# Another order of transposes, splits and squares between the attention stage and unit 8, and one wide select for two

**Trace summary.** The page is one execution under the profiler, slowest core; times in us unless marked ns, Lnnn a source line. Parts: engine busy times, 40 slices in busy tenths (PEclk is TensorE's granted clock), DMA queues, the critical chain, the costliest instruction groups (busy, mean ns, idle before and its releaser), DMA issues.

```text
span 234.0 us, 3167 instructions; the slowest of 8 cores (230.5 to 234.0 us)
## 1 busy us (share of the span) xinstructions
PE 194.0 (83%) x1121; PEld 111.9 (48%) x1121; DVE 202.1 (86%) x313; ACT 137.1 (59%) x134; POOL 162.3 (69%) x149
## 2 busy tenths in 40 slices
PE   0004879999999999967995699999999978997984
PEld 0004545455444545645883489645545524453441
DVE  3999999589998999994999954979999999999941
ACT  8438696997968845755326435575648255345230
POOL 8494199937765966697799069899397975979000
PEclk9999999999999999997999799999999999999999
DMA  4999999799999000000001000100001010010111
GB/s 75 304 342 326 346 270 246 224 307 301 328 347 314 24 1 0 3 0 3 0 0 46 1 0 3 45 26 19 4 0 45 0 48 1 0 45 0 48 45 45
DMA packets 13507, 24.45 MB, mean 105 GB/s; under 512 B 2736, under 2 KB 3760, under 8 KB 12976
## 3 DMA queue, kind: packets, MB, share of 16 engines
q1 hardware_dynamic: 13488, 24.19, 32.5%
HBM read 22.09 MB, written 2.10 MB: 103 GB/s over the span
## 4 chain that ended last, share of the span: by engine, by line
PE 52%; DVE 26%; issue 9%; ACT 7%; DMA 2%; POOL 2%; SPq 0%; DVEq 0%; ACTq 0%; POOLq 0%
PE acc L954 23%; DVE leaf L705 15%; DVE st L735 4%; PE tp L878 4%; PE acc L966 4%; PE acc L968 3%; PE acc L967 3%; ACT area L509 3%; DMA qw<-planes 2%; DVE mk L684 2%; PE acc L984 2%; PE acc L986 2%; PE acc L985 2%; PE tp L903 2%; PE tp L885 2%
## 5 line engine op out<-in xcount | busy, mean ns | idle before, releaser
L337 POOL TENSOR_SCALAR leaf<-b,lutd,lut 128x1024 f32<-128x1024 uint8 x113 | 134.0, 1195 | 36.3 <-DVE leaf L705 24.6
L705 DVE COPY_PREDICATED leaf<-mk,leaf 128x1024 f32<-128x1024 uint8 (+1 forms) x119 | 143.1, 1244 | 9.1 <-POOL leaf L337 5.8
L954 PE MATMUL acc<-area,q_area 128*128 128x512 f16 x256 | 60.8, 382 | 0.6 <-ACT area L459 0.5
L954 PEld LDWEIGHTS acc<-area,q_area 128*128 128x128 f16 x256 | 25.0, 98 | 29.5 <-ACT area L459 1.0
L459 ACT ACTIVATE area<-area,par,der 128x2048 uint8<-128x2048 f32 x16 | 33.3, 2090 | 4.1 <-DMA area<-ctx 4.0
L475 ACT ACTIVATE area<-tp 128x1024 f16<-128x1024 f32 (+1 forms) x9 | 8.4, 929 | 30.4 <-PE tp L878 30.4
L984 PE MATMUL acc<-area 128*128 128x512 f16 x64 | 24.3, 379 | 0.7 <-ACT area L479 0.7
L986 PE MATMUL acc<-area 128*128 128x512 f16 x64 | 24.3, 379 | 0.0
L985 PE MATMUL acc<-area 128*128 128x512 f16 x64 | 24.3, 379 | 0.0
L878 PE MATMUL tp<-ident,leaf 128*128 128x128 f32 x128 | 17.0, 274 | 4.9 <-DVE leaf L705 4.0
L966 PE MATMUL acc<-area,wT_lower 128*128 128x256 f16 x64 | 19.0, 296 | 2.5 <-ACT area L509 2.5
(11 more groups left out here) (119 smaller groups left out, 259.7 us busy)
## 6 DMA issues: line engine op xcount, KB each, us to landing
area<-ctx SPq DMA_DIRECT2D x16, 1024.0 KB, 11.1
xs<-x SPq DMA_DIRECT2D x4, 1024.0 KB, 13.4
out<-q_area SPq DMA_DIRECT2D x8, 256.0 KB, 2.0
qw<-planes SPq DMA_DIRECT2D x4, 256.0 KB, 7.4
lut<-lut SPq DMA_DIRECT2D x1, 64.0 KB, 3.8
par<-par SPq DMA_DIRECT2D x1, 3.0 KB, 3.0
bia<-bias SPq DMA_DIRECT2D x1, 4.0 KB, 14.2
```

Source lines behind the costliest of these rows:

```text
L337: G.tensor_scalar(leaf[:, i] if i else first_leaf(n), b0_bytes(n), lutd[:, n // 2, i:i + 1], lut[:, n // 2, 2 * i:2 * i + 1], ALU.mult, AL ...
L705: V.copy_predicated(L[dst][:, part], mk_bytes[:, bit - 1, part], L[src][:, part]).then_inc(selected, 1)
L954: last = T.matmul(bank(c, t), q1T[:, t, k], q2[:, c % 2, k], start=k == 0, stop=k == KT - 1)
```

**Starting point.**

| what | value |
|---|---|
| median of 3 runs | 235.6 us (234.49 to 235.68) |
| the profiled execution's own time | 235.99 us |
| its span, slowest core | 234.0 us |
| spans of the 8 cores | 230.5 to 234.0 us |
| VectorE (DVE) busy | 202.1 us, 86% |
| TensorE (PE) busy | 194.0 us, 83% |
| GpSimd (POOL) busy | 162.3 us, 69% |
| ScalarE (ACT) busy | 137.1 us, 59% |
| L705, VectorE's selects | x119, 143.1 us busy |
| L337, GpSimd's leaves | x113, 134.0 us busy, 36.3 us idle before them |

**Reference program.**

```
def fake_quant(x, s, z):                       # 8 bits, scale s, zero point z
    return (jnp.clip(jnp.round(x / s + z), 0, 255) - z) * s

def dequant_kbit(qweight, lut, bit):           # bitplanes -> codes -> table look-up
    idx = sum(((qweight[p] >> shifts) & 1) << p for p in range(bit))
    return jnp.take_along_axis(lut, idx, axis=1)            # (O, I)

x = x + tanh(g_xattn[0]) * matmul(fake_quant(layernorm(x)), fake_quant(ctx))    # x1
e = norm(layernorm(x)); mask = e > 64
y = where(mask, layernorm(x) @ w_high.T, layernorm(x) @ w_low.T) + bias
x = x + tanh(g_ffn[0]) * y                     # x: (2, 1024, 2048), ctx: (2, 2048, 2048)
```

**Change tried.** The tree of a unit picks, of leaves 4 to 7, two pairs by bit 1 in one `copy_predicated` over two leaves (2048 columns, the mask read twice) instead of two of 1024 columns. The other selects stay.
VectorE runs two more steps of selects before the first chunk's adds, and the third chunk's adds for the second pair of tiles stand inside and just behind the first pair's statistics. ScalarE takes the last two squares before the low halves of rows 2 and 3, and unit 4's split moves behind all eight rows'. TensorE transposes and splits the second pair's rows between the four products of the first pair, and unit 4 behind them; units 5 to 12 follow one place later, while units 13 to 15 keep theirs. GpSimd's rows 4 to 7 come one leaf earlier.

```diff
-ROWS_AFTER = {(5, 3): (0, 1), (5, 4): (2, 3), (6, 5): (4, 5), (6, 6): (6, 7)}
+ROWS_AFTER = {(5, 3): (0, 1), (5, 4): (2, 3), (6, 4): (4, 5), (6, 5): (6, 7)}
-FILL_AFTER = {9: 8, 12: 9, 15: 10, 18: 11, 20: 12, 24: 13, 26: 14, 28: 15}
-SUBTRACT_AFTER = {8: 7} | {half + 1: m for half, m in FILL_AFTER.items() if m != UNITS - 1}
+FILL_AFTER = {9: 7, 12: 8, 15: 9, 18: 10, 20: 11, 22: 12, 24: 13, 26: 14, 28: 15}
+SUBTRACT_AFTER = {8: 6} | {half + 1: m for half, m in FILL_AFTER.items() if m != UNITS - 1}
-X1_AFTER = {0: (0, 1), 2: (2, 3), 3: (4, 5), 5: (6, 7)}
+X1_AFTER = {0: (0, 1), 2: (2, 3), 4: (4, 5), 5: (6, 7)}
...
             def unit_step(n):
-                if PAIRED + 1 < n <= EARLY:
+                if PAIRED < n <= EARLY:
                     w_low(n - 1)
...
             w_high(2)
+            w_low(2)
             x1_square(0, 1)
             x1_square(1, 1)
-            w_low(2)
+            w_high(3)
             root(4, slice(0, 2))
-            w_high(3)
+            w_low(3)
             x1_square(2, 0)
-            w_low(3)
             x1_square(3, 0)
...
             n_high(2)
             n_high(3)
+            x1_square(2, 1)
+            x1_square(3, 1)
             n_low(2)
             n_low(3)
-            x1_square(2, 1)
-            x1_square(3, 1)
             root(5, slice(2, 4))
-            w_high(4)
-            w_low(4)
             n_high(4)
...
-            for n in range(PAIRED + 1, LAST - 1):
+            for n in range(PAIRED, LAST - 1):
                 unit_step(n)
...
+                def choose_odd(first):
+
+                    for i in range(first, LEAVES):
+                        made(i)
+                    pairs = leaf[:, first:].rearrange("p (a b) n -> p a b n", b=2)[:, :, :, part]
+                    count = (LEAVES - first) // 2
+                    bits = mk_bytes[:, 0:1, part].broadcast_to([P, count, part.stop - part.start])
+                    V.copy_predicated(pairs[:, :, 0], bits, pairs[:, :, 1]).then_inc(selected, count)
+
...
-                choose(4, 1, 5, fresh=(4, 5))
+                choose_odd(4)
                 yield
-                choose(6, 1, 7, fresh=(6, 7))
                 yield
...
-            some(12)
+            some(14)
             x1_chunk(0)
...
-            normal_n(4, PAIRS[0], lambda: some(1))
-            x1_chunk(2, PAIRS[1])
+            normal_n(4, PAIRS[0], lambda: x1_add(2, 2))
+            x1_add(2, 3)
             some(6)
...
                     elif n == PAIRED:
-                        pe.wait_ge(n_lo, 4)
-                    elif n == PAIRED + 1:
                         pe.wait_ge(n_lo, 8)
...
                     pe.wait_ge(w_out, 2 * PAIRED)
-                elif n == 5:
-                    pe.wait_ge(w_out, 2 * PAIRED + 2)
                 elif n % ROWS == 0:
...
             x1_piece(3, 2, p0)
+            w_subtract(2)
             x1_piece(3, 3, p0)
-            w_subtract(2)
+            w_fill(3)
             x1_piece(2, 2, p1)
             x1_piece(2, 3, p1)
-            w_fill(3)
+            w_subtract(3)
             x1_piece(3, 0, p1)
-            w_subtract(3)
-            x1_piece(3, 1, p1)
             n_fill(0)
-            x1_piece(3, 2, p1)
+            x1_piece(3, 1, p1[:1])
             n_fill(1)
+            x1_piece(3, 1, p1[1:])
             n_subtract(0)
+            x1_piece(3, 2, p1[:1])
+            n_subtract(1)
+            x1_piece(3, 2, p1[1:])
+            n_fill(2)
             x1_piece(3, 3, p1)
-            n_fill(2)
-            n_subtract(1)
             n_fill(3)
             n_subtract(2)
             n_subtract(3)
             ffn_pair(0, p0)
-            w_fill(4)
+            n_fill(4)
+            n_fill(5)
             ffn_pair(1, p0)
-            w_subtract(4)
+            n_subtract(4)
+            n_subtract(5)
+            n_fill(6)
             ffn_pair(2, p0)
-            n_fill(4)
-            ffn_pair(3, p0)
-            n_fill(5)
-            n_subtract(4)
-            n_fill(6)
-            n_subtract(5)
             n_fill(7)
             n_subtract(6)
+            ffn_pair(3, p0)
             n_subtract(7)
-            for n in range(PAIRED):
-                ffn_pair(n, p1)
-                if n % 2 == 0:
-                    w_fill(5 + n // 2)
-                else:
-                    w_subtract(5 + n // 2)
-                for o in X1_AFTER.get(n, ()):
-                    x1_fill(o)
-            w_fill(7)
+            w_fill(4)
+            ffn_pair(0, p1)
+            w_subtract(4)
+            x1_fill(0)
+            x1_fill(1)
+            ffn_pair(1, p1)
+            w_fill(5)
+            ffn_pair(2, p1)
+            w_subtract(5)
+            x1_fill(2)
+            x1_fill(3)
+            ffn_pair(3, p1)
+            w_fill(6)
             for n in range(PAIRED, UNITS):
                 ffn(n)
```

**Forecast.** VectorE was taken to set the time in the back half, so unit 9's start counts. The wait before unit 9 (1.0 us) plus the wide select (0.7 us) gave 1.7 us off 235.6, so 233.9 us, range 231.4 to 236.6.

**After the run.** Change in run time: +4.7%.

The changed kernel is slower: the ratio to the kernel before is 1.0471, 95% interval 1.0421 to 1.052, so about 11.1 us on 235.6 us (0.0471 x 235.6). The predicted 233.9 us (range 231.4 to 236.6) missed, and the sign with it.

A forecast was written before the change was run, and what follows sets the result against it.

The forecast's parts named there:

- Step 1: Back half, from about 164 us: VectorE sets the time, TensorE has gaps; what counts is when VectorE gets unit 9 going.
- Step 2: Under the first pair's products: TensorE's waits of 1.69, 1.21, 1.23 us mostly go; VectorE's 3.23 us wait about halves.
- Step 3: Unit 4's transpose moves to about 127 us; sixteen leaves end near 146.5 us, unit 8 within half a microsecond of before.
- Step 4: Before unit 9: VectorE's 1.23 us wait for ScalarE's leaf goes, gaining about 1.0 us.
- Step 5: Unit selects: one wide select of 2.4 us replaces two taking 2.52 us, in seven units of the bound stretch, saving 0.7 us.
- The way to a slower kernel that was named: TensorE waits for GpSimd's rows before transposing unit 4; unit 7's leaves and VectorE start 4 us later, about 238 us.

**Why the prediction was wrong.**

**The main cause.** The change moved the transposes of units 4 to 12 on TensorE one place later among the products, and with that both what feeds VectorE and what ScalarE does behind them. The kernel took 1.0471 of the time before, 11.1 us more. With all these transposes put back (unit 4's even one product earlier than before) and the rest of the change kept, it took 0.987. The late places of units 7 to 12 put alone into the kernel before made it 1.0318. The other part is the late places of units 4 to 8 together: catching up only units 7 to 12, with 7 and 8 still slightly late, left 1.0148, and the step from there to 0.987 is 6.5 us. Putting unit 4 back on top of that changed nothing that can be measured (1.0128), and how the 6.5 us divide among the others was not tried.

**Step 1: VectorE sets the time, so what counts is when unit 9 gets going, and TensorE has gaps to spare.** The first half held, the second is the step that failed. The prediction priced nothing of the later transposes behind unit 9, because TensorE had gaps near the end. The waits of two engines on each other were the term put at nothing. A place on TensorE is also a place on ScalarE: ScalarE waits for the transpose in order, copies its high half, makes leaves for the unit two further on, and only then scales the finished product. After the change TensorE stood 2.91, 4.01 and 2.71 us for such scalings, the transpose of unit 7 came at 154.1 us and that of unit 10 at 188.7 us (149.1 and 175.5 us before, on the slowest core), and VectorE waited for ScalarE's leaves 3.77 us before unit 9 and 3.45 us before unit 12. Before, it waited once, 1.23 us, for such a leaf. The diff showed it: a half-step of 15 in place of 12 for unit 9 stands directly ahead of the product that needs the third scaling, and the table of the scalings was not changed.

**Step 2: the waits between the second pair's rows mostly go, and moving the squares forward halves VectorE's wait of 3.23 us for them.** Right in direction and mis-sized: TensorE's waits were 1.69, 1.21 and 1.23 us before and 0.69, 0.77 and 1.16 us after, so 1.5 of 4.1 us went. The low halves of rows 2 and 3, now behind the last squares, gave 1.6 us back, as the wait before the first pair's first product grew from 1.23 to 2.84 us; the prediction named this delay and gave it no price. VectorE's wait for the squares went altogether. And unit 5's transpose stands behind one product more, and came at 135.45 us, as on the slowest core before.

**Step 3: the unit 4 transpose at about 127 us costs under half a microsecond, since sixteen leaves in a row end where unit 8's leaves did.** The sixteen leaves did run in a row, in 18.85 us, but the estimate was about 2 us early: the transpose started at 128.0 us, the leaves at 129.25 us where 127 was said, and they ended at 148.1 us, where unit 8's had ended at 146.1 us on the slowest core before. In trace time VectorE got to unit 9 at 153.9 us, 2.5 us later than the 151.4 us of that core and not half a microsecond. The comparison also hid how much room there had been. It was made with the slowest core alone, whose granted clock had fallen twice, to 0.72 in 106 to 112 us and to 0.66 in the 5 us after the waits, and whose leaves of unit 8 started at 136.67 us; on a core without such a fall unit 5's transpose was at 132.07 us and those leaves started at 133.28 us. Two cores of the kernel before, in the second of these stretches:

```profile
core 1: us, PE busy (x) PEld busy (x) DVE busy (x) ACT busy (x) POOL busy (x), PEclk, DMA share, GB/s
...
131.00:136.00 5.00, 5.00 (x49) 4.66 (x46) 4.90 (x5) 2.18 (x3) 2.72 (x3) 1.00 0.00 0
...
core 4: us, PE busy (x) PEld busy (x) DVE busy (x) ACT busy (x) POOL busy (x), PEclk, DMA share, GB/s
...
131.00:136.00 5.00, 4.84 (x29) 3.78 (x30) 4.90 (x5) 0.11 (x1) 0.00 (x0) 0.66 0.00 0
```

Against the core without a fall (core 1) VectorE started unit 9 6.3 us late, counted on core 1 of both from VectorE's second add of the first chunk. Unit 4's place was not alone in it: with units 7 to 12 caught up and unit 4 put back too, the ratio was 1.0128 where it was 1.0148 with unit 4 late, as GpSimd then waited 7.63 us for unit 5 and VectorE 2.1 to 3.7 us for ScalarE's leaf of unit 9.

**Step 4: 1.0 us from the wait before unit 9.** It did not go but grew from 1.23 to 3.77 us, by step 1.

**Step 5: the wide select gives 0.7 us.** The forecast took 2.4 us for 2.52 us in seven units, which makes 0.84 us and not 0.7. The size was wrong either way: alone in the kernel before, the wide select gave a ratio of 0.9997 (0.996 to 1.0033). One took 2.45 us against 2.50 us for two in a row, 0.05 us in place of the assumed 0.12, and what it saved over five units (0.16 us) was lost before unit 9 (0.3 us). The Trainium skill, "VectorE: DVE Perf Modes", section "The TRN2 errata — SBUF-src ops pay a fixed extra latency per instruction", says that operations with a source in SBUF pay a fixed time per instruction, so that a larger one pays it less often. By these durations such a cost is an estimated 0.15 us here (two of 1.30 us less one of 2.45 us), and two independent selects in a row took 2.50 us, so they hid about two thirds of it.

**The way to a slower kernel that was named** was TensorE waiting for GpSimd's rows, with 238 us. That wait was 0.69 us. The slower result came another way.

**What to carry to other kernels.**

In a kernel of in-order engines, moving one instruction group on TensorE moves everything that another engine has queued behind its result: for every moved group, write down what that engine does next and which product waits for it, even where TensorE has idle time. A transpose that stands directly, or half a product, in front of the product that needs the scaling queued behind it made TensorE wait 2.7 to 4.0 us; in the kernel before, with three half-products between them (for unit 6 one product of the second pair), it waited for no scaling. Compare a new order with a typical core of the kernel before as well as with the slowest, and change hidden waits and distances in separate steps: here the first, with the other parts of the change, gained 3.1 us and the second cost 14.2 us.

**What the runs showed of the hardware.**

A single wait of TensorE can cost more than its length, when the granted clock falls behind it. TensorE's granted clock after the change on core 2, in the stretches behind the waits of 4.01 and 2.71 us:

```profile
core 2: us, PE busy (x) PEld busy (x) DVE busy (x) ACT busy (x) POOL busy (x), PEclk, DMA share, GB/s
...
179.00:189.00 10.00, 9.88 (x41) 4.41 (x42) 9.83 (x8) 1.09 (x2) 8.46 (x8) 0.85 0.07 27
...
212.00:222.00 10.00, 9.85 (x42) 4.42 (x43) 9.80 (x8) 3.77 (x5) 8.44 (x8) 0.83 0.07 26
```

A mean granted clock of 0.85 over 10 us is a part of the stretch at 1.2 in place of 2.4 GHz. The products took about 0.63 us each from the first one behind the wait of 4.01 us, and from the fourth one behind that of 2.71 us, where they take 0.38 us at full clock. That is an estimated 1.5 and 1.7 us of TensorE on top of the two waits (0.15 and 0.17 of 10 us). The Trainium skill, "TensorE: Matmul & The Clock Gate", section "HAM oscillation — how this bites in real kernels", describes the clock falling back behind a wait between bursts of matmuls; these two stretches agree, with a semaphore wait on ScalarE in place of one on a DMA.

Not every such wait does it. In the kernel before, TensorE waited 2.66 us on core 1 and 2.67 us on core 4 for VectorE's selects of unit 12, up to 190.6 and 194.0 us, and behind it:

```profile
core 1: us, PE busy (x) PEld busy (x) DVE busy (x) ACT busy (x) POOL busy (x), PEclk, DMA share, GB/s
190.00:200.00 10.00, 9.40 (x41) 5.09 (x42) 9.83 (x9) 4.88 (x5) 7.24 (x7) 0.83 0.01 2
...
core 4: us, PE busy (x) PEld busy (x) DVE busy (x) ACT busy (x) POOL busy (x), PEclk, DMA share, GB/s
...
194.00:204.00 10.00, 10.00 (x50) 4.95 (x51) 9.83 (x9) 4.88 (x5) 7.20 (x7) 1.00 0.00 1
```

Whether a core falls differs from core to core in the same execution. In the kernel before, four cores were granted 1.00 in both stretches, 106 to 112 and 131 to 136 us, and started unit 9 on VectorE at 101.5 us; two fell in one of the stretches (to 0.72 in the first or 0.75 in the second) and started it at 103.1 us; two fell in both (to 0.72 and 0.66) and started it at 104.8 us, counted from VectorE's second add of the first chunk. So each fall came with about 1.7 us.
